# Loading W2 in two halves on the hardware queues, and eleven warm-up products of a constant instead of ten of a written tile

### What is the reference?

```python
def _L0_gnn_ref(x, A, W1, W2, W3):
    A2 = A @ A
    A3 = A2 @ A
    f1 = A @ x @ W1
    f2 = A2 @ x @ W2
    f3 = A3 @ x @ W3
    return (f1 + f2 + f3) / 3.0

def reference(x, adj, L0_gnn_W1, L0_gnn_W2, L0_gnn_W3):
    return _layernorm(x + _L0_gnn_ref(x, adj, L0_gnn_W1, L0_gnn_W2, L0_gnn_W3), axis=-1)
```

### Which lines change?

W2 is no longer started by GpSimd when the first part of `x` has landed. Its upper 64 rows go onto SP's queue behind the last rows of `x` and ahead of the first tile of `adj`; its lower 64 rows go onto ScalarE's queue behind W3 and ahead of the first tile of `adj`. GpSimd starts W1 when the first part of `x` has landed, no longer the second. The warm-up products read a bfloat16 constant of ones that the prologue holds in one column, broadcast over 512 columns; the tile `warm`, VectorE's filling of it and TensorE's wait for it are gone, and there are eleven products instead of ten.

```diff
-WARM = 10
+WARM = 11
@@
-        warm = sb("warm", [P, 512], BF16)
@@ sync
             sp.dma_start(x_sb[(G - 1) * Q:(G - 1) * Q + REST, TF, :], x[N - REST:N, :]).then_inc(x_rest_in, 16)
+            sp.dma_start(w_sb[0:F // 2, 1, :], w2[0:F // 2, :]).then_inc(w2_in, 16)
             for t in range(T):
@@ gpsimd
             pool.wait_ge(x_in[0], 16)
-            pool.dma_start(w_sb[:, 1, :], w2).then_inc(w2_in, 16)
-            pool.wait_ge(x_in[1], 16)
             pool.dma_start(w_sb[:, 0, :], w1).then_inc(w1_in, 16)
@@ scalar
             act.dma_start(w_sb[F // 2:, 2, :], w3[F // 2:, :]).then_inc(w3_in, 16)
+            act.dma_start(w_sb[F // 2:, 1, :], w2[F // 2:, :]).then_inc(w2_in, 16)
             act.wait_ge(consts_ready, 1)
@@ vector
-            nc.vector.memset(warm[:], 0.0).then_inc(warm_ready, 1)
@@ tensor
-            pe.wait_ge(warm_ready, 1)
+            ones_row = nc.const_aps.tensor_like(1.0, bank[4][:, :], BF16)
             for i in range(WARM):
-                nc.tensor.matmul(bank[4 + i % 4][:, :], warm[:, 0:P], warm[:, :], start=True, stop=True)
+                nc.tensor.matmul(bank[4 + i % 4][:, :], ones_row[:, 0:P], ones_row, start=True, stop=True)
@@
-            pe.wait_ge(w2_in, 16)
+            pe.wait_ge(w2_in, 32)
```

More of the change, by code:

```diff
@@ L152, in gnn_resnorm @@
         assert verdict < 3 * T - 1
-        warm_ready, ident_ready, x_pad_ready, pads_ready, columns_ready, consts_ready = map(
-            sem, ("warm_ready", "ident_ready", "x_pad_ready", "pads_ready", "columns_ready", "consts_ready"))
+        ident_ready, x_pad_ready, pads_ready, columns_ready, consts_ready = map(
+            sem, ("ident_ready", "x_pad_ready", "pads_ready", "columns_ready", "consts_ready"))
         x_rest_in, w3_in, w2_in, w1_in = map(sem, ("x_rest_in", "w3_in", "w2_in", "w1_in"))
```

### Where does the old version spend its time?

How to read it: one execution, slowest core, us unless ns; L and a number is a source line. 1 busy time by engine, 2 the same in 40 slices (tenths; PEclk the granted TensorE clock), 3 DMA queues, 4 the chain that set the end, 5 groups by cost and what they waited for, 6 DMA issues and landing times.

```text
span 64.5 us, 1334 instructions
## 1 busy us (share of the span) xinstructions
PE 57.8 (90%) x452; PEld 54.2 (84%) x452; DVE 51.7 (80%) x125; ACT 38.1 (59%) x84; POOL 22.9 (36%) x46
## 2 busy tenths in 40 slices
PE   2999995999999999999999999999999999999000
PEld 0336994999999999999999999999999999899000
DVE  3750979999992999999973999299998788878930
ACT  0530068399994688898841699779976861221200
POOL 4343000750222022112222200598504557646630
PEclk9999999999999999999999999999999999999999
DMA  0899999999999999500000000000000000340704
GB/s 0 262 254 314 280 282 306 368 362 367 322 344 369 365 369 361 177 13 15 0 0 0 0 0 0 0 0 0 10 0 0 0 0 9 72 81 0 173 15 95
DMA packets 9419, 9.01 MB, mean 140 GB/s; under 512 B 1144, under 2 KB 9380, under 8 KB 9412
## 3 DMA queue, kind: packets, MB, share of 16 engines
q1 hardware_dynamic: 4676, 4.55, 23.4%
q10 hardware_dynamic: 4480, 4.17, 21.6%
q0 software_dynamic: 256, 0.21, 1.2%
HBM read 8.22 MB, written 0.69 MB: 138 GB/s over the span
## 4 chain that ended last, share of the span: by engine, by line
PE 39%; DVE 17%; DMA 15%; ACT 11%; POOL 7%; issue 6%; POOLq 1%; ACTq 0%; DVEq 0%
PE bank L597 32%; DMA w_sb<-in_L_gnn_W_dram 10%; PE bank L585 7%; ACT low_out L310 6%; POOL v_even L286 5%; DMA x_sb<-in_x_dram 5%; DVE stats L476 4%; ACT std L362 4%; DVE y_sb L471 3%; DVE moments L480 3%; DVE low_sum L437 3%; DVE rstd L451 2%; DVE u_sb L432 2%; POOL y_sb L290 1%; POOL out_dram L293 1%
## 5 line engine op out<-in xcount | busy, mean ns | idle before, releaser
L597 PE MATMUL bank<-v_even,a_t 128*128 128x256 f32 x242 | 31.8, 286 | 0.0
L597 PEld LDWEIGHTS bank<-v_even,a_t 128*128 128x128 f32 x242 | 29.9, 191 | 0.1
L407 DVE STREAM_TRANSPOSE a_turned<-a_nat 128x768 f32<-128x768 f32 (+1 forms) x22 | 18.5, 881 | 1.2 <-DMA a_nat<-in_adj_dram 1.2
L303 ACT ACTIVATE a_t<-a_turned 128x768 fp32r<-128x768 f32 (+1 forms) x22 | 16.2, 784 | 3.7 <-DVE a_turned L407 3.6
L597 PE MATMUL bank<-v_odd,a_t 128*128 128x256 f32 x121 | 16.6, 285 | 0.0
L597 PEld LDWEIGHTS bank<-v_odd,a_t 128*128 128x128 f32 x121 | 15.3, 192 | 0.0
L286 POOL TENSOR_TENSOR v_odd<-u_sb,v_odd 128x128 fp32r<-128x128 f32 x11 | 5.1, 466 | 17.9 <-ACT v_odd L344 17.9
L432 DVE TENSOR_REDUCE u_sb<-bank 128x128 f32<-128x256 f32 x22 | 8.7, 406 | 2.5 <-PE bank L597 1.4
L310 ACT ACTIVATE low_out<-a_nat 128x704 bf16<-128x704 uint16 x12 | 9.4, 782 | 0.2
L290 POOL TENSOR_SCALAR y_sb<-y_sb,moments,rstd 128x128 f32<-128x128 f32 x9 | 7.2, 797 | 6.2 <-DVE rstd L451 6.2
L437 DVE TENSOR_REDUCE low_sum<-a_nat 128x1 f32<-128x704 uint16 x10 | 8.4, 874 | 0.0
(11 more groups left out here) (35 smaller groups left out, 35.3 us busy)
## 6 DMA issues: line engine op xcount, KB each, us to landing
a_nat<-in_adj_dram SPq DMA_DIRECT2D x18, 176.0 KB, 9.3
a_nat<-in_adj_dram ACTq DMA_DIRECT2D x9, 176.0 KB, 8.7
a_nat<-in_adj_dram ACTq DMA_DIRECT2D x9, 149.0 KB, 9.2
a_nat<-in_adj_dram SPq DMA_DIRECT2D x4, 132.0 KB, 11.6
x_sb<-in_x_dram SPq DMA_DIRECT2D x2, 176.0 KB, 3.4
a_nat<-in_adj_dram ACTq DMA_DIRECT2D x2, 132.0 KB, 8.3
out_dram<-y_sb SPq DMA_DIRECT2D x4, 64.0 KB, 1.7
out_dram<-y_sb ACTq DMA_DIRECT2D x4, 64.0 KB, 1.9
```

The lines of the kernel that those rows point to most:

```text
L303: nc.scalar.activation(a_t[:, t, a:b, :], a_turned[:, t % NT, a:b, :], ACT.Copy).then_inc(at_ready, 1)
L407: nc.vector.transpose(a_turned[:, t % NT, a:b, :].rearrange("p s (h r) -> p h s r", r=Q), a_nat[:, t, :, a * Q:b * Q].rearrange("p h (s c) ...
L597: mm = nc.tensor.matmul(ps, a_t[:, t, s, :], v[p][:, s, :, :].rearrange("p h f -> p (h f)"), start=(p == 2 and s == 0), stop=(s == T - 1), ...
```

### How long did it take before?

| | before |
|---|---|
| time, median of 3 | 66.3 us (65.87 to 66.36) |
| time of the profiled execution | 66.31 us |
| span of the profile | 64.5 us |
| PE busy | 57.8 us (90%) |
| DVE busy | 51.7 us (80%) |
| ACT busy | 38.1 us (59%) |
| POOL busy | 22.9 us (36%) |
| chain that ended last: DMA of the weights | 10% of the span |
| chain that ended last: PE, line 597 | 32% of the span |

### Faster or slower?

Change in run time: +1.6%.

The changed kernel took 67.15 us as the median of its first 4 runs (66.75 to 67.29), against 66.33 us before (65.87 to 66.49): a ratio of 1.0165, with a 95% interval of 1.0106 to 1.0225. The interval lies above 1, so in this set it is slower, and whether by 2% is open. The same kernel, timed again in two later sets of 12 runs each beside the kernel before, gave 1.0018 (0.9980 to 1.0056) and 1.0064 (1.0022 to 1.0105): the first of them can't be told from no change, the second is slower, and both are smaller than the first ratio. All three belong to the result.

The account below looks back on a forecast made before the run. The prediction took the landing of tile 5 of adj to limit the gain from W2's 0.72 us wait to 0.26 us at most: 66.3 - 0.26, about 66.0 us, with a range of 65.45 to 66.55 us.

Parts of the forecast that it names:

- that landing: Tile 5 of adj landing, at 20.55 us before the change: expected to move little with W2 ahead of adj.
- the way to the other side: Strongest counter-case: two more issues ahead of adj delay tile 5 by 0.55 us, TensorE takes it 0.3 us later, 66.6 us.
- The wait for W2: TensorE's idle 0.72 us before its first product with W2 at 10.62 us: forecast to go, W2 landing well before 9.90 us.
- The lead: Time TensorE wins by not waiting 0.72 us for W2; what it has at tile 5 it should keep to the end.
- The cap at tile 5: TensorE can take tile 5 of adj, before at 22.67 us, at most 0.26 us earlier if the tile lands when it did.
- The warm-up: Eleven products begun some 0.4 us earlier instead of ten, 0.43 us each, end at about the same moment: no end moves.

### Why was the prediction wrong?

**Main cause.** The prediction was 66.0 us; the change measured 67.15 us against 66.33 in its first four runs, a ratio of 1.0165. What costs the time is W2's two halves in front of `adj` on the hardware queues. In the profiled execution of 67.09 us, `adj` was first issued 0.51 us (SP) and 0.86 us (ScalarE) later than before, its transfers moved 240 GB/s from 5.0 to 9.5 us instead of 293, tile 1 landed 0.96 us later and VectorE started to turn tile 5 0.86 us later. TensorE took tile 5 at 23.41 us in place of 22.67, 0.74 us later, and the execution was 0.78 us longer. W2's part of the change alone (its halves ahead of `adj` and W1 started earlier, the old warm-up) gave 66.70 us and a ratio of 1.0074 (1.0030 to 1.0117); the warm-up part alone (eleven products of the constant, W2 still on GpSimd's queue) gave 66.04 us and 0.9918 (0.9877 to 0.9959). In all seven profiled executions with W2 ahead of `adj` on these queues, whole or in halves, the turning of tile 5 began at 20.60 to 21.41 us, and in the four without at 19.99 to 20.55. With the same halves moved behind tile 0 of `adj`, tile 1 landed at 11.69 us (11.76 before the change), tile 5 at 19.99 us or earlier, and the ratio was 0.9970 (0.9928 to 1.0012).

**The step that failed** is "The bytes on the DMA engines stay the same, W2 only goes ahead of adj, so I expect that landing to move little". The bytes did stay the same, but the landing of tile 5 is where the time is decided, and it moved by 0.86 us in the execution profiled first and by 0.23 and 0.32 us in two later ones. The prediction had named a late tile 5 as the way to the other side, at 0.55 us and 66.6 us, and gave slower by over 1% a chance of 0.09. It named the right place, but its reason, the length of the two issues, is not borne out: with W2 left on GpSimd's queue and a transfer of one row in the place of each half, tile 1 landed 0.37 us later, but tile 5 was turned at 20.45 us (20.55 before). What the step left out is the order: W2 on GpSimd's queue had flowed beside the first tiles of `adj` (6.58 us from issue to landing), while on the hardware queues it stands ahead of them. The Trainium skill, in "DMA: Bandwidth & Descriptors", section "Queues, rings and completion order", says that each DMA engine takes turns between the queues that have work, and takes the descriptors of one queue in their order. The move of the halves behind tile 0 agrees: same queues, same bytes, and tile 1 lands 1.03 us earlier than in the first profile of the change.

**The wait for W2** goes, as forecast: TensorE's first product with W2 starts at 9.12 us with no wait for a weight, where it had waited 0.72 us until 10.62 us. The other 0.78 us of the lead come from its earlier products, which end sooner. But 0.72 us was the wait of one execution: in two kernels that leave W2's load on GpSimd's queue, the warm-up part alone and the two one-row transfers, TensorE waited 0.41 and 0.21 us for it and went on at 9.60 and 9.46 us. In both there was less to gain than the prediction took.

**The lead is lost ahead of tile 5 too.** The prediction let TensorE keep what it won up to tile 5. In the first profile of the change the 1.50 us were gone when TensorE began the products just ahead of tile 5 (21.90 us, 21.83 before), so a tile 5 on time would have brought it no gain either. It lost 0.92 us of them at tile 0: the half of W2 on ScalarE's queue puts off ScalarE's issues of `adj`, and its first write of xW3, which comes behind ten of them, started at 9.09 us instead of 8.15. In all seven profiled executions with W2 or half of it on ScalarE's queue that write started at 8.54 to 9.09 us, and at 8.27 us with all of W2 on SP's queue.

**The cap at tile 5** was the right idea and mis-sized: 0.26 us is the time from the end of ScalarE's write, 22.41 us, to TensorE's taking of the tile. Where TensorE stood waiting for that write, it took the tile 0.14 us after its end, with the whole change (23.27 and 23.41 us) and with the warm-up part alone (22.23 and 22.37 us), so about 0.12 us were to be had. With the warm-up part alone TensorE took tile 5 0.30 us earlier than before, 0.18 us of which is tile 5 itself coming earlier in that execution, and the kernel took 66.04 us. That this is the predicted 66.0 us is chance: it is half of the change.

**The warm-up** was forecast to move no end. In the first profile of the whole change that held: its products ended at 5.52 us (5.65 before) and the transposes of `x` began at 5.36 us (5.51 before). But alone, with W2 where it was, the warm-up part gave a ratio of 0.9918, where the prediction put it at nothing. In its trace the eleven products took 3.85 us (4.74 in the whole change), the transposes of `x` start at 5.23 us and take 1.39 us (1.93 before), and W2, which GpSimd issued 0.28 us earlier than before because the first part of `x` had landed earlier, lets TensorE go on at 9.60 us. How much of that is the warm-up and how much an earlier landing of `x` in that execution isn't told apart.

**A second loss was not foreseen.** With an extra transfer ScalarE's queue has 24 issues up to about 18 us, and in four of the eight profiled executions with one, the 24th took 1.60 to 1.66 us instead of about 0.46. ScalarE's next write then comes 1.3 us late, and TensorE stands for 1.08 to 1.13 us shortly ahead of tile 5. In the three executions without an extra transfer on ScalarE's queue, which have 23 issues up to that time, none was held. Two of the three profiled executions of the whole change had it, at 67.40 and 67.03 us, so a late `adj` and a held issue are two ways to the same 67 us. In the first, at 67.09 us, no issue was held.

**What stays open.** The ratio of 1.0165 did not return in full: two sets of 12 runs gave 1.0018 (0.9980 to 1.0056) and 1.0064 (1.0022 to 1.0105), and parts that simply add would give 0.999. The late turning at 21.41 us was not seen again either (20.78 and 20.87 us). Why the transfers were that slow in the first execution, with the engines busy, isn't settled. That the order ahead of tile 0 is what counts rests on the traces: the interval of the kernel with the halves behind tile 0 overlaps that of the first later set, on the same chip, and its ratio leaves out the four longest of its 11 executions (67.00 to 67.43 us; 0.9995 by the medians of all). W1's earlier start is not the cause: without it the change took 66.73 us, beside 66.45 with it. Between the queues the runs decide little: all of W2 on SP's queue 1.0049 (1.0000 to 1.0098), all on ScalarE's 0.9983 (0.9932 to 1.0035). How often an issue is held in runs without a profile, and so how much of the loss with W2's part alone is a late `adj` and how much a held issue, can't be read.

### What carries over to other kernels?

Find the first place at which the busiest engine meets the transfer that is the limit; here every execution ended 43.6 to 43.8 us after TensorE took tile 5 of `adj`, so a wait removed ahead of it is worth no more than the slack there. A small load put in front of the stream that feeds that place can cost more than the wait it removes, with the byte count unchanged; here the same load behind the stream's first tile did not delay the stream (tile 1 at 11.69 us, 11.76 before), though the kernel was not clearly faster (0.9970, 0.9928 to 1.0012). Read a wait from more than one execution before counting on it: the wait for W2 was 0.72, 0.41 and 0.21 us in three executions with the load in the same place. Ask also what else the issuing engine has to do: ScalarE's issues held up its own first write. Test the parts of a change one by one: here one half gained 0.8% and the other lost 0.7%.

### What did the runs show of the hardware?

- A transfer issue on ScalarE's queue can be held for 1.60 to 1.66 us among issues of 0.32 to 0.48 us, in the middle of straight code, and holds ScalarE's next instruction for 1.3 us. In the four traces that have it, a packet of 16,384 bytes on the instruction queue starts within 0.3 us of the held issue; in the traces without a hold such a packet starts at about the same issue too, so the connection is likely but not shown. The Trainium skill, in "Runtime: NRT & Kernel Launch", section "Instruction fetch mechanics", says that instructions are refilled in blocks of 16 KiB by a queue of their own, and that crossing a block is mostly hidden; the packets in these traces agree with the size, and the hold would be a case in which it isn't hidden.
- With the DMA engines busy throughout (share 1.02 to 1.09), the same stream of `adj` moved 240 GB/s after the change, 293 before it and 308 with W2 behind tile 0 between 5.0 and 9.5 us, and from 12 to 18 us 360 GB/s after the change and 353 before it. A busy DMA share alone did not say how much was moved.
